# Drain of a fused attention and feed-forward kernel: new order and buffers, 64-token attention tiles, plain fp32 in the last product

### What does this kernel compute?

```python
xn = layernorm(x)
q, k, v, u = split(xn @ Wqkvu.T + bqkvu)            # 16 heads of 16
q, k = lrpe(silu(q)), lrpe(silu(k))                 # t -> [t*cos(theta*n), t*sin(theta*n)]
o = einsum('bhmn,bhne->bhme', einsum('bhmd,bhnd->bhmn', q, k), v)
attn = (u * (layernorm(o) * ln_w + ln_b)) @ Wout.T + bout
xr = mu_r * xn + (1 - mu_r) * shift(xn)             # shift: the token before
xk = mu_k * xn + (1 - mu_k) * shift(xn)
ffn = sigmoid(xr @ W_r.T) * (square(relu(xk @ W_k.T)) @ W_v.T)
out = x + attn + ffn
```

### What does the change do?

`attend` covers 64 tokens with one matmul instead of 32. In the drain z has four homes, the old one and three dead buffers; the affine results of units 3, 4, 5 and 7 go to the dead rotation table. The mixtures of unit 7 are scaled, added and cut one step ahead, into the dead projection weights (only the cut of xr comes in the drain as before). The output product of unit 7 is done in plain fp32, on a copy of the output weights that is loaded again. The lists of all engines are re-ordered, and the residual of F6 is added later.

```diff
@@ -117,6 +117,10 @@
         angle_pair = q_rot[:, 1].rearrange("p g n -> p (g n)").rearrange("p (t g n) -> p t g n", t=T, g=GROUPS)
+        w_out = v_sb[:].rearrange("p t j e -> p (t j e)")[:, 0:C * D].rearrange("p (c d) -> p c d", c=C)
+        rot_aff = [rot[:, i].rearrange("p t d -> p (t d)").rearrange("p (c n) -> p c n", c=C) for i in range(2)]
+        k_rot_z = [k_rot[:].rearrange("p t s d -> p (t s d)")[:, i * T * D:(i + 1) * T * D].rearrange("p (t d) -> p t d", t=T)
+                   for i in range(2)]
         x_second = k_act[:].rearrange("p c n -> p (c n)").rearrange("p (t d) -> p t d", t=T)
@@ -155,11 +159,22 @@
+        def xk_parts(f):
+            return (w_hi[:, :, 0:2 * D], w_lo[:, :, 0:2 * D]) if f == F7 else (kg_hi[:], kg_lo[:])
+
+        def xr_parts(f):
+            return (w_hi[:, :, 2 * D:4 * D], w_lo[:, :, 2 * D:4 * D]) if f == F7 else (xr_hi[:], xr_lo[:])
+
         def g_of(c):
-            return (xn_hi, xn_lo) if c in (TAIL - 1, TAIL, TAIL + 1, U - 1) else (kg_hi, kg_lo)
+            return (xn_hi, xn_lo) if c in (TAIL - 1, TAIL + 1) else (kg_hi, kg_lo)
         def aff_of(c):
-            return xk_mix if c < TAIL - 1 else q_aff
+            if c < TAIL - 1:
+                return xk_mix
+            return q_aff if c == TAIL + 2 else rot_aff[c in (TAIL - 1, TAIL + 1)]
+
+        def z_of(c):
+            return z if c <= TAIL else k_sb if c == TAIL + 1 else k_rot_z[c - TAIL - 2]
@@ -171,7 +186,7 @@
         res_loaded = [sem(f"res_loaded{i}") for i in range(Y_SLOTS)]
-        last_loaded = sem("last_loaded")
+        last_loaded, w_out_loaded = sem("last_loaded"), sem("w_out_loaded")
         stored = [sem(f"stored{i}") for i in range(Y_SLOTS)]
@@ -281,6 +296,9 @@
                     load_x(s + 2)
+                if s == U - 1:
+                    sp.wait_ge(kv_done, U)
+                    sp.dma_start(w_out, w_mix[:, 3]).then_inc(w_out_loaded, 16)
                 if s % NBLK == NBLK - 1:
@@ -371,9 +389,10 @@
                 rstd_o(c, 1)
-                if c < U - 2:
+                if c == TAIL:
                     turn_kv(c + 2)
-                if c == TAIL:
+                elif c == TAIL + 2:
+                    turn_kv(c + 1)
                     add_residual(F6)
@@ -450,14 +469,20 @@
                 act.wait_ge(xk_ready, f + 1)
-                wait(act, kf_done, 2 * f)
-                wait(act, w_done, 2 * min(max(f + 1 - LAG, 0), TAIL - 1))
-                nc.scalar.activation(kg_hi[:], xk_mix[:], ACT.Copy).then_inc(xk_hi_ready, 1)
+                if f == F7:
+                    act.wait_ge(kv_proj, T * U)
+                else:
+                    wait(act, kf_done, 2 * f)
+                    wait(act, w_done, 2 * min(max(f + 1 - LAG, 0), TAIL - 1))
+                nc.scalar.activation(xk_parts(f)[0], xk_mix[:], ACT.Copy).then_inc(xk_hi_ready, 1)
...
                 act.wait_ge(xr_ready, f + 1)
-                wait(act, r_done, 2 * f)
-                nc.scalar.activation(xr_hi[:], xr_mix[:], ACT.Copy).then_inc(xr_hi_ready, 1)
+                if f == F7:
+                    act.wait_ge(u_proj, 2 * U)
+                else:
+                    wait(act, r_done, 2 * f)
+                nc.scalar.activation(xr_parts(f)[0], xr_mix[:], ACT.Copy).then_inc(xr_hi_ready, 1)
@@ -488,21 +513,27 @@
                 act.wait_ge(nmr2_ready, n)
-                wait(act, z_turned, 2 * c)
-                wait(act, rv_ready, 2 * done_f(c + LAG))
+                if c <= TAIL:
+                    wait(act, z_turned, 2 * c)
+                    wait(act, rv_ready, 2 * done_f(c + LAG))
+                elif c == TAIL + 1:
+                    act.wait_ge(k_rot_ready, T * U)
+                else:
+                    act.wait_ge(kv_done, U)
                 for i in range(2):
                     t = 2 * h + i
-                    nc.scalar.activation(z[:, t], o_ps(c, h)[:, i * D:(i + 1) * D], ACT.Identity,
+                    nc.scalar.activation(z_of(c)[:, t], o_ps(c, h)[:, i * D:(i + 1) * D], ACT.Identity,
                                          bias=nmr2[:, t:t + 1], scale=rstd2[:, t:t + 1]).then_inc(z_ready, 1)
...
                     act.wait_ge(xk_lo_ready, c + LAG)
-                elif c == TAIL - 1:
+                elif c == U - 2:
                     act.wait_ge(q_spread[j], 64 * U)
                 else:
-                    act.wait_ge(g_lo_ready, 2 * c)
+                    act.wait_ge(k_rot_ready, T * U)
+                    wait(act, g_lo_ready, 2 * (c - 2) if c > TAIL else 0)
                 nc.scalar.activation(aff_of(c)[:, j], turn_ps[:, j], ACT.Identity, bias=lnb[:, j:j + 1], scale=lnw[:, j:j + 1]
@@ -513,10 +544,10 @@
                     act.wait_ge(u_proj, 2 * U)
-                elif c == U - 2:
-                    act.wait_ge(kf_done, 2 * U)
+                elif c == TAIL:
+                    act.wait_ge(kf_done, 2 * F7)
                 else:
-                    act.wait_ge(w_done, 2 * c if c < U - 1 else 2 * (U - 2))
+                    act.wait_ge(w_done, 2 * (c - 1))
                 nc.scalar.activation(g_of(c)[0][:, j], aff_of(c)[:, j], ACT.Copy).then_inc(g_hi_ready, 1)
@@ -610,11 +641,11 @@
                         keep_u(a, 0)
+                        keep_xn(s + 1, parts(s + 1), whole)
                     else:
+                        keep_xn(s + 1, parts(s + 1), whole)
+                        keep_u(a, 0)
                         norm_o(c, 1)
-                    keep_xn(s + 1, parts(s + 1), whole)
-                    if c is not None:
-                        keep_u(a, 0)
                     keep_u(a, 1)
@@ -633,10 +664,13 @@
                     keep_q(a, 1)
+                    high_xr(F6)
                     norm_o(c, 1)
+                    high_xk(F7)
                     keep_u(a, 0)
+                    scale_xr(F7, 0)
+                    scale_xr(F7, 1)
                     keep_u(a, 1)
-                    high_xr(F6)
                     break
@@ -659,30 +693,27 @@
             relu_k(F6, 1)
+            square_k(F6, 1)
             tanh_r(F6, TAIL, 0)
-            square_k(F6, 1)
+            high_xr(F7)
             tanh_r(F6, TAIL, 1)
-            high_xk(F7)
-            scale_xr(F7, 0)
-            scale_xr(F7, 1)
             norm_o(C4, 0)
             norm_o(C4, 1)
-            high_xr(F7)
             affine(C4, 0)
             affine(C4, 1)
+            norm_o(C5, 0)
             high_g(C4, U, 0)
             high_g(C4, U, 1)
-            norm_o(C5, 0)
             relu_k(F7, 0)
             norm_o(C5, 1)
+            square_k(F7, 0)
+            norm_o(C6, 0)
             relu_k(F7, 1)
-            square_k(F7, 0)
             affine(C5, 0)
...
             high_g(C5, U, 1)
-            norm_o(C6, 0)
             norm_o(C6, 1)
@@ -694,8 +725,6 @@
             affine(C7, 1)
-            high_g(C7, U, 0)
-            high_g(C7, U, 1)
@@ -865,11 +894,13 @@
                 dve.wait_ge(xk_hi_ready, f + 1)
-                nc.vector.tensor_tensor(kg_lo[:], xk_mix[:], kg_hi[:].bitcast(F32), ALU.subtract).then_inc(xk_lo_ready, 1)
+                hi, lo = xk_parts(f)
+                nc.vector.tensor_tensor(lo, xk_mix[:], hi.bitcast(F32), ALU.subtract).then_inc(xk_lo_ready, 1)
...
                 dve.wait_ge(xr_hi_ready, f + 1)
-                nc.vector.tensor_tensor(xr_lo[:], xr_mix[:], xr_hi[:].bitcast(F32), ALU.subtract).then_inc(xr_lo_ready, 1)
+                hi, lo = xr_parts(f)
+                nc.vector.tensor_tensor(lo, xr_mix[:], hi.bitcast(F32), ALU.subtract).then_inc(xr_lo_ready, 1)
@@ -999,7 +1030,6 @@
                         mix_xr(g)
-                        mix_xk(F7)
                     rotate_k(a, 3)
@@ -1007,6 +1037,9 @@
                 if s + 1 == U:
+                    mix_xk(F7)
+                    low_xk(F7)
+                    mix_xr(F7)
                     break
@@ -1034,50 +1067,46 @@
             low_ka(F6, 1)
-            finish(C3, 0)
-            rotate_q(C7, 0)
-            finish(C3, 1)
             stats_o(C4, 0)
             stats_o(C4, 1)
-            mix_xr(F7)
+            finish(C3, 0)
+            finish(C3, 1)
+            rotate_q(C7, 0)
             gate_v(F6, 0)
+            stats_o(C5, 0)
             gate_v(F6, 1)
-            low_xk(F7)
-            stats_o(C5, 0)
             gate_u(C4, 0)
...
             low_g(C4, 1)
+            stats_o(C6, 0)
+            low_ka(F7, 0)
+            stats_o(C6, 1)
             rotate_q(C7, 1)
+            low_ka(F7, 1)
             low_xr(F7)
-            finish(C4, 0)
             gate_u(C5, 0)
             gate_u(C5, 1)
-            stats_o(C6, 0)
+            finish(C4, 0)
             low_g(C5, 0)
-            stats_o(C6, 1)
+            low_g(C5, 1)
             finish(C4, 1)
-            low_g(C5, 1)
-            low_ka(F7, 0)
-            low_ka(F7, 1)
-            finish(C5, 0)
+            stats_o(C7, 0)
             gate_u(C6, 0)
             gate_u(C6, 1)
-            stats_o(C7, 0)
```

(69 more changed lines are left out.)

### What did one profiled run look like?

How to read it: one execution, slowest core, us unless ns; L and a number is a source line. 1 busy time by engine, 2 the same in 40 slices (tenths; PEclk the granted TensorE clock), 3 DMA queues, 4 the chain that set the end, 5 groups by cost and what they waited for, 6 DMA issues and landing times.

```text
span 263.9 us, 7707 instructions
## 1 busy us (share of the span) xinstructions
PE 240.1 (91%) x3028; PEld 193.3 (73%) x3028; DVE 209.1 (79%) x483; ACT 185.3 (70%) x349; POOL 62.9 (24%) x81
## 2 busy tenths in 40 slices
PE   8797999699999999979999999999999987699793
PEld 7576886487778778857888788887887765586673
DVE  4796793895699679966978889887869499979795
ACT  2868788839937974869269953998087691988760
POOL 2130200050014003370405405270305005662100
PEclk9999999999999999999999999999999999799999
DMA  7905115206704540481071703370242403511014
GB/s 236 373 17 128 37 42 118 82 7 131 185 0 83 121 121 20 82 193 51 0 161 38 206 4 59 102 159 5 35 127 59 106 11 111 117 28 62 24 79 159
DMA packets 10227, 24.28 MB, mean 92 GB/s; under 512 B 1616, under 2 KB 2512, under 8 KB 10064
## 3 DMA queue, kind: packets, MB, share of 16 engines
q1 hardware_dynamic: 9040, 20.03, 26.5%
q0 software_dynamic: 1008, 3.67, 8.3%
q10 hardware_dynamic: 144, 0.10, 0.1%
HBM read 10.94 MB, written 4.19 MB: 57 GB/s over the span
## 4 chain that ended last, share of the span: by engine, by line
PE 52%; ACT 14%; issue 12%; DVE 9%; POOL 5%; DMA 4%; SPq 2%; DVEq 0%; ACTq 0%; POOLq 0%
PE tok_ps L1120 14%; PE ch_ps L1138 14%; PE ch_ps L1131 8%; PE ch_ps L1163 6%; PE tok_ps L1191 3%; PE kv_ps L1176 2%; ACT x_in L399 2%; POOL rstd L321 2%; PE turn_ps L1202 2%; SPq L265 2%; DMA kv_swap<-kv_bd 1%; ACT xn_t L413 1%; PE tok_ps L1125 1%; ACT q_aff L431 1%; DMA q_rot<-q_aff 1%
## 5 line engine op out<-in xcount | busy, mean ns | idle before, releaser
L423 ACT ACTIVATE k_sb<-tok_ps 128x256 f32<-128x256 f32 x32 | 12.3, 384 | 39.1 <-PE tok_ps L1125 39.0
L312 POOL TENSOR_TENSOR rstd<-ve,neg_half 128x4 f32<-128x4 f32 (+1 forms) x9 | 9.6, 1062 | 110.2 <-DVE nmr L720 110.2
L321 POOL TENSOR_TENSOR rstd<-ve,neg_half 128x2 f32<-128x2 f32 x16 | 17.5, 1095 | 46.8 <-DVE nmr L736 46.8
L1131 PE MATMUL ch_ps<-xn_hi,w_hi 128*128 128x512 f32 x64 | 26.2, 409 | 0.0
L1131 PE MATMUL ch_ps<-xn_lo,w_hi 128*128 128x512 f32 x64 | 25.3, 395 | 0.0
L1131 PE MATMUL ch_ps<-xn_hi,w_lo 128*128 128x512 f32 x64 | 25.2, 394 | 0.0
L800 DVE TENSOR_TENSOR k_rot<-k_sb,rot 128x512 f32<-128x512 f32 x32 | 21.5, 686 | 4.5 <-ACT k_sb L423 3.6
L1120 PE MATMUL tok_ps<-w_hi,xn_hi 128*128 128x512 f32 x64 | 20.3, 399 | 1.1 <-issue 0.6
L1120 PE MATMUL tok_ps<-w_hi,xn_lo 128*128 128x512 f32 x64 | 20.1, 396 | 0.0
L1120 PE MATMUL tok_ps<-w_lo,xn_hi 128*128 128x512 f32 x64 | 20.1, 395 | 0.0
L806 DVE TENSOR_TENSOR q_rot<-q_rot,rot_t 128x1024 f32<-128x1024 f32 x16 | 18.9, 1219 | 0.3 <-ACT rot_t L535 0.3
(11 more groups left out here) (170 smaller groups left out, 692.7 us busy)
## 6 DMA issues: line engine op xcount, KB each, us to landing
q_rot<-q_aff SPq DMA_DIRECT2D x64, 128.0 KB, 2.3
y<-x_cm POOLq DMA_DIRECT2D x7, 512.0 KB, 5.5
out<-y SPq DMA_DIRECT2D x7, 512.0 KB, 3.1
x_in<-x_tm SPq DMA_DIRECT2D x6, 512.0 KB, 3.5
q_rot<-w_qkvu SPq DMA_DIRECT2D x2, 512.0 KB, 5.3
q_rot<-w_mix SPq DMA_DIRECT2D x1, 1024.0 KB, 8.5
x_in<-x_tm SPq DMA_DIRECT2D x2, 256.0 KB, 3.2
k_act<-x_tm SPq DMA_DIRECT2D x1, 512.0 KB, 6.5
```

Source lines behind the costliest of these rows:

```text
L321: nc.gpsimd.tensor_tensor(rstd2[:, at], ve2[:, at], neg_half[:, at], ALU.pow).then_inc(rstd2_ready, 1)
L423: nc.scalar.activation(k_sb[:, t], tok_ps[t % 2][:, 0:D], ACT.Silu).then_inc(k_ready, 1)
L1131: ins = nc.tensor.matmul(ps[:], w_parts[wp][:, c, w0:w0 + P], x_parts[xp][:, c], start=c == 0 and (xp, wp) == (0, 0), stop=c == C - 1 and ...
```

### What were the times without the change?

| What | Value |
|---|---|
| time, median of 3 runs | 264.9 us (264.74 to 266.41) |
| the profiled execution: its own time, its span | 265.72 us, 263.9 us |
| busy share of TensorE, VectorE, ScalarE, GpSimd | 91%, 79%, 70%, 24% |
| TensorE busy, 200 to 210 us | 9.74 us |
| TensorE busy, 220 to 230 us | 6.08 us, granted clock 0.87 |
| TensorE busy, 230 to 240 us | 10.00 us, granted clock 0.96 |
| VectorE busy, 200 to 210 and 210 to 220 us | 5.80 and 9.54 us |
| the chain that ended last, by engine | PE 52%, ACT 14%, issue 12%, DVE 9%, POOL 5%, DMA 4% |

### Did it help?

The edit cost 2.0% of the run time.

| | before | after |
|---|---|---|
| time, median | 265.29 us (4 runs) | 270.92 us (4 runs, 270.41 to 271.23) |
| ratio, 95% interval | | 1.0205 (1.0164 to 1.0246) |
| span of the profiled execution | 263.9 us | 269.4 us |
| start of unit 7's KV sum on TensorE | 207.79 us | 208.79 us |
| from there to the end of the span | 56.1 us | 60.6 us |

A forecast was written before the change was run, and what follows sets the result against it. TensorE bounds the kernel up to about 208 us, no engine in the drain. Gains of 1.2, 2.5 and 0.6 us make 4.3, less 1.2 for fp32: 3.1 us, so 261.8 us, 8 times in 10 between 259.2 and 265.4.

The forecast's parts named there:

- 2.5 us from holes filled and clock dips avoided: TensorE in the drain: three extra z buffers and early attention let units 5 to 7 go on earlier, gaining 2.5 us.
- The 1.2 us from an earlier KV chain: Drain: affine into the rotation table ends a wait, so the swap and GpSimd's rotation and rstd come about 1.2 us earlier.
- The affine that I had quoted: Unit 3's affine, said to wait for the spread of q, start at 209.16 us and hold VectorE from the KV sum.
- The tiles: Attention: halving its instructions gains 0.6 us, shortening 2 us a unit only a little, since the same columns stream.
- The strongest way to the other side: Attention: 64-token tiles run no faster side by side, a half taking 2 us instead of 1, sixteen times: 276 us.
- The plain fp32 product: Unit 7's output product, at the very end: four plain fp32 products instead of split ones cost 1.2 us more.
- a short wait: End of the drain: the later last turn leaves the plain fp32 product a short wait; no size given.

### Why was the prediction wrong?

The prediction was 261.8 us, 3.1 us less than before. The kernel took 270.92 us against 265.29, a ratio of 1.0205. "Drain" below is the time from the start of unit 7's KV sum on TensorE to the end of the span, in the profiled execution.

**The main cause** is the new order of VectorE's list in the middle of the drain. Unit 7's r products need two things from VectorE, the low cut of the xr mixture and the finished first output of unit 4. The change put both behind the low cut of unit 7's squared keys, for which ScalarE was not ready before 239.85 us. TensorE stood still for 5.72 us, and then ran six matmuls at half clock, 0.43 us apart instead of 0.23, which is another 1.2 us. With only that part of VectorE's list put in the order of need, the changed kernel took 262.97 us, 0.9937 of the kernel before, where the change as it was had 1.0205: about 7 us less. The converse holds as well: the two low cuts moved ahead of the xr cut in the kernel before, with nothing else of the change, cost about 4 us (269.37 us, 1.0153).

**The step that failed** is "2.5 us from holes filled and clock dips avoided", with the new order of the lists put at no cost. It took the three new z buffers and the early attention as making units 5 to 7 free of each other, and counted the holes of the old timeline as filled. A buffer takes away one wait; each engine still works through its own list in order, and I had not gone through the new one of VectorE. Going through it would have shown a first sign: `low_xr(F7)` had moved from before `low_ka(F7, 0)` to behind `low_ka(F7, 1)`, and TensorE's r product comes before anything that needs the latter. The expected effect did exist in the first half of the drain, where the holes of 1.46 and 2.45 us became none and 0.64 us, but one of 1.62 us came in their place before the attention of unit 4. TensorE's holes of 0.2 us and more in the drain add up to 7.0 us in the kernel before and 10.6 us in the changed one. With VectorE's middle in the order of need and the last statistics early they are 4.6 us; with the tiles changed alone they are 4.2 us.

**One line was not the whole of it.** In the changed kernel, the xr cut moved forward alone gave 269.23 us and left the drain as long as it was (61.2 us against 60.6): the wait went over to the second r product, 4.17 us for the output of unit 4 behind the same low cut.

**The 1.2 us from an earlier KV chain** cannot be credited to the moved work. By the clock of the two profiled executions the KV sum of unit 7 on TensorE even began 1.0 us later, at 208.79 us instead of 207.79. But the execution of the changed kernel had lost 1.68 us by the second KV sum, up to which both kernels do the same (last section). Counted from the second KV sum, the KV sum of unit 7 began 0.7 us earlier than before and the attention of unit 4 began 1.0 us earlier. With the tiles changed alone, however, the same two began 1.1 and 2.0 us earlier. So the rest of the change took back 0.4 and 0.9 us where I had counted a gain of 1.2. One reason can be seen: the high cut of unit 7's xk mixture had been put ahead of the first copy of u in ScalarE's list, and waited 1.71 us there for VectorE to mix; TensorE then waited 0.86 us for that copy. I had looked at VectorE's idle time for room, and not at what the moved work would stand in front of. No run took this part back alone, so its share is read from the trace. The affine that I had quoted, at 209.16 us behind the spread of q, is the second half of unit 3's and not the first, which had run at 205.89 us. The wait for the spread did go, but both halves now came after that cut and the copies of u, from 208.85 us on.

**The tiles were undervalued.** I gave them 0.6 us, for the attention's own time. That time did not fall (2.09 us a unit against 2.01), but with the tiles changed alone the kernel before went from 265.97 to 261.80 us. The waits of TensorE with no engine behind them fell from 5.1 to 1.8 us, of which 0.55 us is a hole ahead of any attention that varies between executions, and the second transfer of the KV swap fell from 3.91 to 2.00 us. What links either to the tiles stays open. The row for the first was in the timeline that I quoted, a hole of 1.47 us inside an attention that ended on nothing but issue. The Trainium skill, page "TensorEngine Tiling (Array Packing)", section "Instruction Overhead", warns that every matmul carries a fixed cost; the trace does not show one here, since half as many matmuls take no less time. The strongest way to the other side that I named, tiles that take twice as long, did not occur. Its figure of 276 us does not add up either: 1 us more for each of sixteen halves, on top of the forecast, would be 277.8 us.

**The plain fp32 product** was priced at 1.2 us more. In TensorE's timeline it cost 0.8 us: from the first matmul of unit 7's output to the end of the last, 3.84 us (262.15 to 265.99) against 3.03 us (256.70 to 259.73). Here the mechanism was right and the size a little high. No run took it out alone.

**A second fault of order** stands near the end. The statistics of the last half of attention came 3.1 us after the attention had ended, behind the outputs and cuts of units 5 and 6, and the last turn waited 1.91 us. I had written of "a short wait" after that turn and saw none before it. Moved forward, they gave 1.5 us with VectorE's middle in order (261.44 us after 262.97), and as much without (267.77 after 269.23).

**The sum.** The tiles alone give a ratio of 0.9871 to the kernel before. The whole change with both faults of order mended gives 0.9883, and the same drain of 53.2 us. Each ratio is good to about 0.5%, or 1.4 us. So the rest of the change, z buffers, early cuts, early attention and the fp32 product together, has no net effect that these runs can tell; its parts may well cancel, as none was run alone. Between the change as it was (1.0205) and the mended one (0.9883) lie 3.2% or about 8.5 us, and the two differ in nothing but the order in which VectorE does the same work. That the mended kernel, with 261.44 us, comes so near to the forecast of 261.8 is luck: the tiles gave about 3.4 us where I had 0.6, and the rest gave about nothing where I had 2.5.

### What carries over to other kernels?

When a change re-orders the lists of in-order engines, go through each new list and ask of every entry that can wait what stands behind it, and who needs that first; an added buffer frees nothing that is queued behind a wait. Mend the whole group at once: a single entry pulled forward may only hand the wait to the next one. And where holes that end on issue stand inside runs of a hundred or more tiny matmuls, try fewer and larger ones, even if their own time stays the same.

### What I had not expected of the hardware

**The clock after a hole.** After the hole of 5.72 us in the changed kernel six matmuls came 0.43 us apart instead of 0.23, and with the xr cut early, behind a hole of 4.17 us, the granted clock was 0.51 from 240.8 to 247 us. That is the half level, 1.2 of 2.4 GHz. So the hole of 5.72 us cost 1.2 us more than itself. The Trainium skill, page "TensorE: Matmul & The Clock Gate", section "HAM oscillation", says that TensorE is throttled after idle gaps and starts the next burst cold; the trace agrees, with 0.43 us for 0.23.

But the same hole need not have the same effect. The kernel before and the one after run the same matmuls up to 27 us, with holes of 1.76 and 1.77 us in the first KV sum. Behind it, first before and then after:

```profile
26.73 0.27 PE L1176 MATMUL kv_ps<-v_sb,k_rot 128*32 128x33 f32 x8 [1.76 <-issue]
26.93 1.53 PE L1110 MATMUL ch_ps<-const,q_rot 128*128 128x128 f32 x12
```

```profile
26.72 0.27 PE L1213 MATMUL kv_ps<-v_sb,k_rot 128*32 128x33 f32 x8 [1.77 <-issue]
26.92 2.72 PE L1139 MATMUL ch_ps<-const,q_rot 128*128 128x128 f32 x12
```

The second fell to the half level, and its next KV sum began 1.68 us later. The second KV sum and that of unit 7, first before and then after:

```profile
45.22 1.30 PE L1176 MATMUL kv_ps<-v_sb,k_rot 128*32 128x33 f32 x128
...
207.79 1.30 PE L1176 MATMUL kv_ps<-v_sb,k_rot 128*32 128x33 f32 x128
```

```profile
46.90 1.30 PE L1213 MATMUL kv_ps<-v_sb,k_rot 128*32 128x33 f32 x128
...
208.79 1.30 PE L1213 MATMUL kv_ps<-v_sb,k_rot 128*32 128x33 f32 x128
```

A difference of 1 or 2 us between two profiled executions may be no more than this, which is why the drains are compared from a landmark.

**A copy that is slower in some kernels.** The swap of the KV matrix between partitions is the same two transfers for each batch in all kernels. The last of these four landed in 3.9 us in both kernels with 32-token tiles and in 2.0 to 2.1 us in the six with 64-token tiles; the other three took 1.9 to 2.0 us in both kinds. Whether the load of instructions is what slows it stays open.
